# A mixture-of-experts token-shift kernel: the last result tile in two halves in banks of their own, the final wait on another engine, and one joint wait of TensorE at each expert's start

## What was changed

The last result tile (expert 15, tokens 384 to 511) is computed in two halves of 256 columns. Each half has its own PSUM bank, its own 24 matmuls with the same 24 weight loads, its own pair of VectorE operations and its own scatter of 128 rows by 256 features. The final waits on the scatters move from GpSimd to SyncE. In `up`, TensorE waits once, ahead of the first hidden tile of each expert, for all four steps of weights and tokens, instead of ahead of each step for its own.

```diff
+    TAIL = ((0, D // 2), (D // 2, D))
...
+        tail_bank = psum("tail_bank")
...
@@ sync
+            for t in range(ST - 1):
+                sp.wait_ge(s_scat[t], 16 * E)
+            sp.wait_ge(s_scat[ST - 1], 16 * (E - 1 + len(TAIL)))
@@ gpsimd
+            def scatter_tail(part):
+                lo, hi = TAIL[part]
+                t = ST - 1
+                a = E * ST - 1
+                pool.wait_ge(s_res, E * ST + part)
+                pool.indirect_dma_start(out, bass.IndirectOffsetOnAxis(row_tok[:, a:a + 1], 0),
+                                        xrow[:, t, lo:hi], None,
+                                        element_offset=lo).then_inc(s_scat[t], 16)
...
+                    if e + 1 == E and t + 1 == ST:
+                        for part in range(len(TAIL)):
+                            scatter_tail(part)
+                        continue
                     scatter(e, t)
...
-            for t in range(ST):
-                pool.wait_ge(s_scat[t], 16 * E)
@@ vector
+            def result_tail(part):
+                lo, hi = TAIL[part]
+                t = ST - 1
+                n = E * ST - 1
+                bank = (acc[t], tail_bank)[part]
+                dve.wait_ge(s_D, n + 1 + part)
+                if part == 0:
+                    dve.wait_ge(s_gat[t], 16 * E)
+                    dve.wait_ge(s_cur[t], 16 * E)
+                dve.scalar_tensor_tensor(gate[:, t, lo:hi], bank[:, 0:hi - lo], mask[:, n:n + 1],
+                                         gate[:, t, lo:hi], ALU.mult, ALU.mult).then_inc(s_y, 1)
+                dve.wait_ge(s_y, n + 1 + part)
+                dve.tensor_tensor(xrow[:, t, lo:hi], gate[:, t, lo:hi], xrow[:, t, lo:hi],
+                                  ALU.add).then_inc(s_res, 1)
...
-                    for t in range(ST):
+                    for t in range(ST - 1):
                         result(e, t)
+                    for part in range(len(TAIL)):
+                        result_tail(part)
@@ tensor, in up(e, m)
+                if m == 0:
+                    pe.wait_ge(s_wlo, e * NCH + KD)
+                    pe.wait_ge(s_xlo, (e + 1) * KD)
                 for k in range(KD):
-                    if m == 0:
-                        pe.wait_ge(s_wlo, e * NCH + k + 1)
-                        pe.wait_ge(s_xlo, e * KD + k + 1)
@@ tensor
+            def down_tail(part):
+                lo, hi = TAIL[part]
+                t = ST - 1
+                bank = (acc[t], tail_bank)[part]
+                if part == 0:
+                    pe.wait_ge(s_relu, (E - 1) * KF + 5 + t)
+                rows = slice(t * P, (t + 1) * P)
+                for k in range(KF):
+                    mm = triple(bank[:, 0:hi - lo], h_hi[:, k, rows], h_lo[:, k, rows],
+                                wv_hi[:, k, lo:hi], wv_lo[:, k, lo:hi], k == 0, k == KF - 1)
+                mm.then_inc(s_D, 1)
...
-                    down(e, t)
+                    if e + 1 == E and t + 1 == ST:
+                        for part in range(len(TAIL)):
+                            down_tail(part)
+                    else:
+                        down(e, t)
```

More of the change, by code:

```diff
@@ L818, in triple @@
             def triple(bank, hi, lo, m_hi, m_lo, first, last):
-                pe.matmul(bank[:, :], hi, m_hi, start=first, stop=False)
-                pe.matmul(bank[:, :], hi, m_lo, start=False, stop=False)
-                return pe.matmul(bank[:, :], lo, m_hi, start=False, stop=last)
+                pe.matmul(bank, hi, m_hi, start=first, stop=False)
+                pe.matmul(bank, hi, m_lo, start=False, stop=False)
+                return pe.matmul(bank, lo, m_hi, start=False, stop=last)
             def warm():
@@ L868, in receptance @@
                     rows = slice(t * P, (t + 1) * P)
-                    mm = triple(acc[t], xr_hi[:, g % 2, k, rows], xr_lo[:, g % 2, k, rows],
+                    mm = triple(acc[t][:, :], xr_hi[:, g % 2, k, rows], xr_lo[:, g % 2, k, rows],
                                 wr_hi[:, k, :], wr_lo[:, k, :], k == 0, k == KD - 1)
@@ L913, in up @@
                 cols = slice(m * P, (m + 1) * P)
+                if m == 0:
+                    pe.wait_ge(s_wlo, e * NCH + KD)
+                    pe.wait_ge(s_xlo, (e + 1) * KD)
                 for k in range(KD):
-                    if m == 0:
-                        pe.wait_ge(s_wlo, e * NCH + k + 1)
-                        pe.wait_ge(s_xlo, e * KD + k + 1)
-                    mm = triple(acc[m % 4], wk_hi[:, k, cols], wk_lo[:, k, cols], xk_hi[:, k, :],
+                    mm = triple(acc[m % 4][:, :], wk_hi[:, k, cols], wk_lo[:, k, cols], xk_hi[:, k, :],
                                 xk_lo[:, k, :], k == 0, k == KD - 1)
@@ L929, in down @@
                         pe.wait_ge(s_hlo, e * KF + k + 1)
-                    mm = triple(acc[t], h_hi[:, k, rows], h_lo[:, k, rows], wv_hi[:, k, :], wv_lo[:, k, :],
+                    mm = triple(acc[t][:, :], h_hi[:, k, rows], h_lo[:, k, rows], wv_hi[:, k, :], wv_lo[:, k, :],
                                 k == 0, k == KF - 1)
+                mm.then_inc(s_D, 1)
[9 more added lines that the diff above has]
+                                wv_hi[:, k, lo:hi], wv_lo[:, k, lo:hi], k == 0, k == KF - 1)
                 mm.then_inc(s_D, 1)
```

## The program it belongs to

```python
xprev = concat([shift_state[:, None, :], x[:, :-1]], axis=1)
xk = x + (xprev - x) * time_maa_k
xr = x + (xprev - x) * time_maa_r
e_idx = token_ids * HASH_PRIME % E
pos = ...                                  # rank of the token among those of its expert
slot = where(pos < C, e_idx * C + pos, E * C)          # a token too many is dropped
expert_in = zeros(E * C + 1, D).at[slot].set(xk)[:E * C].reshape(E, C, D)
h = square(relu(einsum('ecd,edf->ecf', expert_in, w_key)))
expert_out = einsum('ecf,efd->ecd', h, w_value)
y = concat([expert_out, 0])[slot]
out = x + sigmoid(einsum('btd,ed->bte', xr, w_recept)) * y
```

## The kernel as it stood

| what | value |
|---|---|
| time of three runs, median | 891.34 us |
| the profiled execution: its time, its span | 891.13 us, 889.4 us |
| TensorE matmuls (PE) | busy 881.7 us (99% of the span), 3923 of them |
| TensorE weight loads (PEld) | busy 727.6 us (82%), 3923 of them, 185 ns each |
| VectorE (DVE) | busy 732.3 us (82%) |
| ScalarE (ACT) | busy 417.8 us (47%) |
| GpSimd (POOL) | busy 519.9 us (58%) |
| granted TensorE clock | 0.998 of full speed |
| TensorE waiting, by the view of waits | 1.3 us on the first zeros, 1.0 us on the first weights, nothing else |

### Its profile

The page is one execution under the profiler, slowest core; times in us unless marked ns, Lnnn a source line. Parts: engine busy times, 40 slices in busy tenths (PEclk is TensorE's granted clock), DMA queues, the critical chain, the costliest instruction groups (busy, mean ns, idle before and its releaser), DMA issues.

```text
span 889.4 us, 10908 instructions
## 1 busy us (share of the span) xinstructions
PE 881.7 (99%) x3923; PEld 727.6 (82%) x3923; DVE 732.3 (82%) x1017; ACT 417.8 (47%) x646; POOL 519.9 (58%) x470
## 2 busy tenths in 40 slices
PE   8999999999999999999999999999999999999997
PEld 6888888888888888888888888888888888888886
DVE  6876855879898989898989898989898988889862
ACT  7765656754344434444444434343535353535350
POOL 2000006677777776767776767776777676772411
PEclk9999999999999999999999999999999999999999
DMA  8575548765858585848484848585857575755521
GB/s 299 196 264 180 202 145 297 246 223 186 274 167 274 169 259 173 270 157 287 139 292 137 292 143 289 154 276 167 262 169 262 177 251 192 238 198 170 173 88 47
DMA packets 73910, 186.41 MB, mean 210 GB/s; under 512 B 11776, under 2 KB 12032, under 8 KB 73856
## 3 DMA queue, kind: packets, MB, share of 16 engines
q1 hardware_dynamic: 46064, 101.80, 35.6%
q0 software_dynamic: 27648, 83.91, 27.6%
q10 hardware_dynamic: 144, 0.00, 0.0%
HBM read 152.11 MB, written 33.55 MB: 209 GB/s over the span
## 4 chain that ended last, share of the span: by engine, by line
PE 98%; issue 1%; DMA 0%; POOL 0%; DVE 0%; SPq 0%; ACT 0%; POOLq 0%
PE acc L820 32%; PE acc L822 32%; PE acc L821 32%; PE acc L832 1%; PE rt_bank L891 0%; DMA wr_raw<-w_recept_t 0%; POOL out L381 0%; PE rt_bank L900 0%; DVE gate L741 0%; DVE xrow L744 0%; ACT wr_hi L475 0%; SPq L267 0%; SPq L266 0%; PE rt_bank L878 0%; PE rt_bank L877 0%
## 5 line engine op out<-in xcount | busy, mean ns | idle before, releaser
L374 POOL DMA_INDIRECT pair_even<-pairs,row_pair x128 | 141.0, 1102 | 164.1 <-DVE row_pair L661 125.4
L467 ACT ACTIVATE hid<-acc 128x512 f32<-128x512 f32 x128 | 76.6, 599 | 266.1 <-PE acc L822 266.1
L820 PE MATMUL acc<-xk_hi,wk_hi 128*128 128x512 f32 x512 | 199.6, 390 | 0.0
L822 PE MATMUL acc<-xk_hi,wk_lo 128*128 128x512 f32 x512 | 199.5, 390 | 0.0
L821 PE MATMUL acc<-wv_lo,h_hi 128*128 128x512 f32 x512 | 199.4, 389 | 0.0
L822 PE MATMUL acc<-wv_hi,h_lo 128*128 128x512 f32 x512 | 199.4, 389 | 0.0
L820 PE MATMUL acc<-wv_hi,h_hi 128*128 128x512 f32 x512 | 199.4, 389 | 0.0
L821 PE MATMUL acc<-xk_lo,wk_hi 128*128 128x512 f32 x512 | 199.3, 389 | 0.0
L374 POOL DMA_INDIRECT pair_odd<-pairs,row_pair x128 | 139.4, 1089 | 43.4 <-issue 38.7
L381 POOL DMA_INDIRECT out<-xrow,row_tok x64 | 85.3, 1332 | 113.0 <-DVE xrow L744 103.6
L729 DVE TENSOR_TENSOR hid<-hid 128x512 f32<-128x512 f32 x128 | 88.4, 691 | 51.6 <-ACT hid L467 49.8
(11 more groups left out here) (119 smaller groups left out, 1225.3 us busy)
## 6 DMA issues: line engine op xcount, KB each, us to landing
raw<-w_key SPq DMA_DIRECT2D x64, 512.0 KB, 4.8
raw<-w_value SPq DMA_DIRECT2D x64, 512.0 KB, 4.0
gates<-gate SPq DMA_DIRECT2D x64, 256.0 KB, 2.2
xT<-xs_t SPq DMA_DIRECT2D x63, 256.5 KB, 4.4
pair_even<-pairs,row_pair POOLq DMA_INDIRECT x128, 3.4
pair_odd<-pairs,row_pair POOLq DMA_INDIRECT x128, 3.1
wr_raw<-w_recept_t SPq DMA_DIRECT2D x4, 256.0 KB, 4.4
xrow<-x,row_tok POOLq DMA_INDIRECT x64, 5.2
```

The costliest lines, as they stand in the source:

```text
L374: pool.indirect_dma_start(pair[e % 2][:, i, :], None, pairs, bass.IndirectOffsetOnAxis(row_pair[:, a:a + 1], 0)).then_inc(s_pair[e % 2], 16)
L467: act.activation(hid[:, n % H_SLOTS, :], acc[n % 4][:, :], ACT.Relu).then_inc(s_relu, 1)
L820: pe.matmul(bank[:, :], hi, m_hi, start=first, stop=False)
L822: return pe.matmul(bank[:, :], lo, m_hi, start=False, stop=last)
```

## Forecast, written ahead of the run

The prediction took TensorE, busy for 99% of the span, to bound the kernel. Its terms, -0.3 - 0.5 - 0.3 + 0.5 = -0.6 us, led from 891.34 to 890.7 us, range 889.5 to 892.2 us.

## Timing with the edit

Run time stayed within half a per cent, down by 0.12%.

| | before | after |
|---|---|---|
| median of 32 runs | 891.47 us | 890.35 us |
| ratio, 95% interval | | 0.9988 [0.9982, 0.9993] |
| the profiled execution's span | 889.4 us | 888.6 us |

The kernel became about 1.1 us faster (0.6 to 1.6 us by the interval), and its direction is clear of the noise. These are the first lines of the page of the kernel after.

What follows compares the result with a forecast made beforehand.

Steps and rivals of the forecast that it cites:

- four terms: Expert starts -0.3, VectorE's last operations -0.5, last scatter and SyncE wait -0.3, doubled weight loads +0.5: sum -0.6 us.
- no change beyond 0.2%: Whole kernel's time within 0.2% of before: chance 0.76, against 0.12 for faster and 0.12 for slower.
- Fewer waits of TensorE: At expert starts, fewer waits save at most 0.04 us per expert, 0.6 us over 16; counted as 0.3 us.
- the joint wait would not stall: At expert 15's start, the last low part is ready 0.5 us ahead of the first matmul, so no stall.
- Half the columns on VectorE: Behind the last matmul, half the columns take perhaps 0.5 us off VectorE's two operations of 0.75 + 0.69 us.
- the first half's scatter would be over in time: In the last tile, the first half's scatter is over before the second half's result is there.
- Half the bytes and the wait on SyncE: At the last scatter, GpSimd still handles 128 rows; half the bytes and waiting on SyncE may give 0.3 us.
- Twice the weight loads: In the last tile, 48 loads instead of 24 take between 5.44 and 6.5 us; counted as +0.5 us.
- The way to the other side: Last tile's loads don't overlap, 185 ns each: 8.9 us, 3.4 us more, ending near 894.0 us; no chance of its own.

## Review

### Why the prediction was right, and where it missed

The forecast was 890.7 us, a gain of 0.6 us from four terms, and no change beyond 0.2% as the likeliest case. Measured were 890.35 us against 891.47 us. The main cause is the end of the program, behind the last matmul: VectorE finishes a last piece of 256 columns instead of 512 (0.53 us less), and from the last scatter's issue to the end 2.88 us pass instead of 3.61 us (0.73 us less), of which some 0.4 us come from GpSimd's closing drain, which now runs beneath the scatter. The halves' matmuls gave 0.31 us back. Nothing moved at the experts' starts.

- **Fewer waits of TensorE, forecast at -0.3 us: missed, it is nothing.** The 12 matmuls of an expert's first hidden tile took 2.76 us before, after, and in the kernel before with the joint wait alone, and from the first matmul of expert 0 to that of expert 15 the three took 653.56, 653.55 and 653.56 us. The 0.04 us by which the 12 exceed half of a 24-matmul tile were taken for the price of waits, and they are not: in expert 0 the 12 took 2.72 us with the same eight waits as in the others. That the joint wait would not stall was right: the last low part was ready 0.49 us ahead of the first matmul.
- **Half the columns on VectorE, forecast at -0.5 us: right.** From the release of VectorE's last result to the scatter's issue 1.22 us pass instead of 1.75 us; the two operations take 0.48 and 0.42 us instead of 0.75 and 0.69 us. That the first half's scatter would be over in time was right too: issued at 882.84 us, it landed 2.4 us later, at 885.2 us, and the second was issued at 885.72 us.
- **Half the bytes and the wait on SyncE, forecast together at -0.3 us: the mechanism right, the size off.** They measured -0.73 us. The forecast gave no price to what the waiting engine does behind its wait. The landing of the last scatter, 2.4 us after its issue instead of 2.7 us, is 0.3 us of it. The other 0.4 us are the wait's engine: before, GpSimd's drain of 0.383 us began at 888.8 us, behind the landing; with the wait elsewhere it began ahead of the last scatter's record and ran beneath it. In the kernel before with the waits moved alone, issue to end was 3.19 us with SyncE and 3.27 us with VectorE instead of 3.61 us; in the changed kernel with the waits put back on GpSimd it was 3.44 us instead of 2.88 us, with a drain of 0.465 us. Two engines doing the same shows that it is GpSimd's late ending that costs.
- **Twice the weight loads, forecast at +0.5 us as pacing by loads: the size near, the mechanism wrong.** The forecast took a half-width matmul for half of a whole one (0.113 us) and, as slower, the weight loads at up to 0.136 us each. The last tile's matmuls took 5.75 us instead of 5.44 us, +0.31 us. At 256 columns a matmul takes 0.120 us and at 512 columns 0.2267 us, which is one column per cycle at 2.4 GHz and some 13 ns per matmul; 24 matmuls more make 24 x 0.013 = 0.31 us. What the 13 ns are stays open. The loads pace only below that: with the tile in four quarters of 128 columns a matmul took 0.112 us, the distance of its loads, where its columns would allow 0.067 us, and the kernel took 895.03 us.
- **The way to the other side, weight loads of 0.185 us that don't overlap, to 894.0 us: did not come.** (With 3.4 us in the place of 0.5 us its own sum gives 893.6 us.) In that kernel with quarters, loads with records of 0.19 us start 0.11 us apart; a record's length is not the rate.

So errors stood against each other: the fewer waits were credited with 0.3 us and gave nothing, while the stretch behind the last scatter gave 0.4 us more than forecast and the narrower matmuls cost 0.2 us less. That they nearly cancelled is luck. In the profiled executions the end sums to 0.31 - 0.53 - 0.73 = -0.95 us, inside the interval of the measured gain (0.6 to 1.6 us). What the medians' 1.12 us have beyond that can be noise: in the seven profiled executions the release of the third result tile's result lies anywhere from 878.39 to 879.02 us, and nearly all of this stems from the first phase, because from the first matmul of expert 0 to that mark six of the seven took 691.89 us and the seventh 691.99 us, with the joint wait or without it.

### What to carry to other kernels

Read a kernel's end as a chain of its own, by pieces from one mark: a few tenths of a microsecond there show plainly in one trace where the times of ten runs don't resolve them. Let an engine that ends its program cheaply wait for the last DMA, and GpSimd reach its end while that DMA is under way. Splitting the last tile pays while the matmuls' width keeps them above the distance of the weight loads: 256 columns cost 0.31 us and gave 0.8 us at the end (0.53 on VectorE, 0.3 on the scatter; with GpSimd waiting only 0.17 of the latter), 128 columns cost 5.2 us and gave 0.3 us more on VectorE.

### What the runs showed of the hardware that was not expected

- GpSimd's drain at the program's end took 0.383 us in the kernel before and 0.465 us with the halves, where it stood behind the last landing; SyncE's took 7 ns and VectorE's 17 ns in that place. Begun ahead of the last scatter's record it lasts 2.8 to 3.2 us, until 0.2 to 0.4 us past the landing.
- A matmul of fp32r with its own weight load takes, in the result tiles, 0.417 ns per column and about 13 ns more, at 512 and at 256 columns, and 0.112 us at 128. The Trainium skill's page TensorE: Matmul & The Clock Gate (section Back-to-back issue gap) gives N / 2.4 + 2.5 ns for the gap of an isolated matmul; in this stream of loads and matmuls the slope agrees, the constant here is 13 ns, and the measurement decides.
